# Scalar and PSUM operands in the GroupNorm chain, and new orders of the operations on four engines

**Profiler page.** One profiled execution on the slowest core, in us unless ns is written; L12 is line 12 of the kernel. 1 busy time (PEld: TensorE's weight loads), 2 busy tenths in 40 slices (PEclk: granted clock), 3 DMA queues, 4 the chain that ended last, 5 costly groups with the idle time before them and its releaser, 6 DMA issues.

```text
span 995.6 us, 22579 instructions
## 1 busy us (share of the span) xinstructions
PE 879.8 (88%) x8521; PEld 585.7 (59%) x8521; DVE 873.8 (88%) x1467; ACT 804.5 (81%) x2348; POOL 581.0 (58%) x413
## 2 busy tenths in 40 slices
PE   0557898989999998999999898999999899999987
PEld 0125666656666666666666565666666666666663
DVE  6889899999989998998999999998989989886556
ACT  2827797997979797997989797987879789888982
POOL 0303576575656576575567576575657657668660
PEclk9667998999989998998999999998989999999999
DMA  9360032242223233231324223232323111012113
GB/s 268 100 161 1 2 122 74 67 127 67 87 68 105 65 98 96 66 110 54 96 65 129 65 86 109 67 96 67 96 65 99 33 33 65 33 33 65 57 41 96
DMA packets 49021, 80.45 MB, mean 81 GB/s; under 512 B 11537, under 2 KB 11665, under 8 KB 48785
## 3 DMA queue, kind: packets, MB, share of 16 engines
q1 hardware_dynamic: 48912, 79.01, 26.1%
HBM read 40.45 MB, written 38.54 MB: 79 GB/s over the span
## 4 chain that ended last, share of the span: by engine, by line
DVE 46%; PE 33%; POOL 11%; ACT 6%; issue 3%; DMA 1%; SPq 1%; DVEq 0%; ACTq 0%
PE tm L534 8%; DVE z L1315 8%; DVE bn L1158 6%; POOL ge_lo L957 5%; POOL rs L949 5%; PE hl L443 5%; DVE bn L1089 4%; DVE X L1133 4%; PE tm L529 4%; PE tp L546 3%; ACT z L719 3%; DVE gsq_ch L1193 3%; PE hl L335 2%; PE hl L448 2%; DVE x_lo L1294 2%
## 5 line engine op out<-in xcount | busy, mean ns | idle before, releaser
L949 POOL TENSOR_TENSOR rs<-ssq,neg_half 128x4 f32<-128x4 f32 x196 | 220.4, 1126 | 282.2 <-ACT z L719 281.2
L719 ACT ACTIVATE z<-tm 128x194 f32<-128x194 f32 x784 | 249.8, 336 | 131.0 <-PE tm L534 129.0
L957 POOL TENSOR_TENSOR ge_lo<-ge,ge_hi 128x512 f16<-128x512 f32 (+1 forms) x190 | 325.3, 1731 | 31.9 <-ACT ge_hi L749 31.9
L1315 DVE TENSOR_TENSOR z<-tm,rs 128x768 f32<-128x768 f32 x196 | 186.2, 950 | 41.4 <-POOL rs L949 41.1
L731 ACT ACTIVATE ge<-tp,par 128x512 f32<-128x512 f32 x196 | 153.4, 783 | 16.8 <-PE tp L546 15.0
L719 ACT ACTIVATION_READ_ACCUMULATOR z<-tm 128x1 f32 x784 | 166.4, 212 | 0.1
L749 ACT ACTIVATE ge_hi<-ge 128x512 f16<-128x512 f32 (+1 forms) x190 | 160.2, 853 | 2.9
L546 PE MATMUL tp<-cst,z 128*128 128x128 f32 x784 | 127.0, 287 | 9.0 <-DVE z L1315 7.4
L546 PEld LDWEIGHTS tp<-cst,z 128*128 128x128 f32 x784 | 89.9, 147 | 32.7 <-DVE z L1315 18.3
L534 PE MATMUL tm<-w_hi,ge_hi 128*128 128x192 f16 x392 | 103.2, 263 | 0.0
L534 PE MATMUL tm<-w_hi,ge_lo 128*128 128x192 f16 x392 | 102.7, 262 | 0.0
(11 more groups left out here) (199 smaller groups left out, 2229.5 us busy)
## 6 DMA issues: line engine op xcount, KB each, us to landing
X<-x SPq DMA_DIRECT2D x48, 512.0 KB, 3.8
out<-X SPq DMA_DIRECT2D x48, 512.0 KB, 2.9
X<-x SPq DMA_DIRECT2D x96, 128.0 KB, 4.0
out<-X SPq DMA_DIRECT2D x96, 128.0 KB, 3.0
X<-weights SPq DMA_DIRECT2D x1, 1024.0 KB, 11.4
XL<-x SPq DMA_DIRECT2D x16, 32.0 KB, 3.2
out<-left SPq DMA_DIRECT2D x2, 256.0 KB, 3.1
cst<-consts SPq DMA_DIRECT2D x1, 320.0 KB, 5.9
```

The source lines that it names most:

```text
L719: last = nc.scalar.activation(z[n][:, 2 * h + k, i * TW:(i + 1) * TW], tm[h][:, i, k * TW:(k + 1) * TW], ACT.Square, scale=float(C) ** -0. ...
L949: nc.gpsimd.tensor_tensor(rs[n][:, 2 * h:2 * h + 2, :], ssq[n][:, 2 * h:2 * h + 2, :], neg_half[0:TT, 0:4].rearrange("p (i k) -> p i k", i=2),
L957: nc.gpsimd.tensor_tensor(ge_lo[n][:, g % 2, PART[h], :], ge[n][:, PART[h], :], ge_hi[n][:, g % 2, PART[h], :], ALU.subtract).then_inc(s_g ...
L1315: nc.vector.tensor_tensor(z[n][:, 2 * h:2 * h + 2, 0:2 * C].rearrange("p k (i o) -> p i k o", i=2), tm[h][:, :, 0:2 * TW].rearrange("p i ( ...
```

**Starting point.**

- median of 3 runs: 990.19 us (986.34 to 994.72)
- profiled execution, its own time: 997.34 us
- span of its profile: 995.6 us
- TensorE busy: 879.8 us (88%)
- VectorE busy: 873.8 us (88%)
- ScalarE busy: 804.5 us (81%)
- GpSimd busy: 581.0 us (58%)
- mean granted TensorE clock: 0.942

**Reference program.**

```python
x = x + conv0(_gn(x))                 # conv0: y = h @ Hadamard (256x256, cut to 192)
h = _gn(x)                            # 32 groups of 6 channels, eps 1e-5
h = einsum('bhwc,oc->bhwo', h, W1) + b1
h = gelu(_layernorm(h, g1, beta1))    # over the 192 channels, eps 1e-6
h = einsum('bhwc,oc->bhwo', h, W2) + b2
h = gelu(_layernorm(h, g2, beta2))
h = einsum('bhwc,oc->bhwo', h, W3) + b3
x = x + h
```

**Modification.** In the chain on VectorE, the subtraction of b3, the square of the channel means and its addition to the variances (two links before) are now tensor_scalar operations for each column (one link), with per-partition scalars. The group variance reads the group means and squares from PSUM beside one SBUF operand, and the PSUM bank is released after the subtraction and no longer after the copy. The two shifts are tensor_scalar operations. The chain on VectorE, cut to its core:

```diff
 
@@ -1187,13 +1187,16 @@
                     if ns.stop == 2:
 
                         joined()
-                        mark(nc.vector.tensor_tensor(gst[:, :, 0, 1], gst[:, :, 0, 1], b3, ALU.subtract))
+                        for k in range(2):
+                            last = nc.vector.tensor_scalar(gst[:, k, 0, 1:2], gst[:, k, 0, 1:2], b3[:, k:k + 1], None, ALU.subtract)
+                        mark(last)
                 elif stage == 2:
                     joined()
-                    mark(nc.vector.tensor_tensor(gsq_ch[:, ks, ns], gst[:, ks, 0, ns], gst[:, ks, 0, ns], ALU.mult))
-                elif stage == 3:
-                    joined()
-                    mark(nc.vector.tensor_tensor(gst[:, ks, 1, ns], gst[:, ks, 1, ns], gsq_ch[:, ks, ns], ALU.add))
+                    for k in range(2)[ks]:
+                        for n, q in images:
+                            mean = gst[:, k, 0, n:n + 1]
+                            last = nc.vector.tensor_scalar(gst[:, k, 1, n:n + 1], mean, mean, gst[:, k, 1, n:n + 1], ALU.mult, ALU.add)
+                    mark(last)
                 else:
                     if j == 1:
                         dve.wait_ge(s_acc, 4)
@@ -1215,14 +1218,16 @@
                     reads = reads_before(j) + 1
                     dve.wait_ge(s_gred, reads)
                     nc.vector.tensor_copy(gmu[:, :, :].rearrange("p s (k n) -> p k s n", k=2),
-                                          gp[:, 0:8].rearrange("p (k s n) -> p k s n", k=2, s=2)).then_inc(s_gread, 1)
-                    dve.wait_ge(s_gread, reads)
-                    mark(nc.vector.tensor_tensor(gsq[:, :], gmu[:, 0, :], gmu[:, 0, :], ALU.mult))
+                                          gp[:, 0:8].rearrange("p (k s n) -> p k s n", k=2, s=2)).then_inc(s_gmu, 1)
+                    dve.wait_ge(s_gmu, j + 1)
+                    mark(nc.vector.tensor_tensor(gsq[:, :].rearrange("p (k n) -> p k n", k=2), gp[:, 0:8].rearrange("p (k s n) -> p k s n", k=2, s=2)[:, :, 0, :],
+                                                 gmu[:, 0, :].rearrange("p (k n) -> p k n", k=2), ALU.mult))
                 elif stage == 1:
                     joined()
-                    mark(nc.vector.tensor_tensor(gvar[:, :], gmu[:, 1, :], gsq[:, :], ALU.subtract))
+                    nc.vector.tensor_tensor(gvar[:, :].rearrange("p (k n) -> p k n", k=2), gp[:, 0:8].rearrange("p (k s n) -> p k s n", k=2, s=2)[:, :, 1, :],
+                                                 gsq[:, :].rearrange("p (k n) -> p k n", k=2), ALU.subtract).then_inc(s_gread, 1)
                 else:
-                    joined()
+                    dve.wait_ge(s_gread, reads_before(j) + 1)
                     nc.vector.tensor_scalar(gvar[:, :], gvar[:, :], 0.0, GN_EPS, ALU.max, ALU.add).then_inc(s_gvar, 1)
 
             def gn2_shift(j):
@@ -1233,11 +1238,8 @@
                 q = chain_images(j)[1]
                 dve.wait_ge(s_grs, j + 1)
                 for k in range(2):
-                    last = nc.vector.scalar_tensor_tensor(out=gshift2[:, k, 2 * q:2 * q + 2],
-                                                          in0=gmu[:, 0, 2 * k + 1:2 * k + 2].to_broadcast([128, 2]),
-                                                          scalar=b3[:, k:k + 1],
-                                                          in1=scale2(q, k).to_broadcast([128, 2]),
-                                                          op0=ALU.add, op1=ALU.mult)
+                    last = nc.vector.tensor_scalar(gshift2[:, k, 2 * q:2 * q + 2], gmu[:, 0, 2 * k + 1:2 * k + 2].to_broadcast([128, 2]),
+                                                   b3[:, k:k + 1], scale2(q, k), ALU.add, ALU.mult)
                 last.then_inc(s_gshift[1], 1)
 
             def gn1_shift(j, stage):
@@ -1249,7 +1251,7 @@
                 if stage == 0:
                     dve.wait_ge(s_grs, j + 1)
                     for k, rows in ((0, slice(0, 128)), (1, slice(0, 64))):
-                        last = nc.vector.tensor_tensor(gshift1[rows, k:k + 1], gmu[rows, 0, 2 * k:2 * k + 1], scale1(q, k)[rows], ALU.mult)
+                        last = nc.vector.tensor_scalar(gshift1[rows, k:k + 1], gmu[rows, 0, 2 * k:2 * k + 1], scale1(q, k)[rows], None, ALU.mult)
                     mark(last)
```

The chain acts only where `chain_at(g)` is an image, in `step_norm` and at times in `last`; elsewhere its calls are empty. The orders of all steps are new on TensorE, ScalarE, GpSimd and VectorE. VectorE, the repeated steps and `last`:

```diff
             def step(g):
@@ -1389,12 +1390,12 @@
                 scaled_lo(h_unit(g + 1), 0)
                 normalise(g, 0, 1)
                 stats_x1(h_unit(g), 1)
-                scaled_left_lo(h_unit(g + 1))
                 final_ab(g - 2)
                 x1_split_lo(unit_at(g + 1), 0)
                 normalise(g - 1, 1, 0)
                 x1_split_lo(unit_at(g + 1), 2)
                 scaled_lo(h_unit(g + 1), 2)
+                scaled_left_lo(h_unit(g + 1))
                 normalise(g - 1, 1, 1)
                 final_c(g - 2)
                 stats_x1(h_unit(g), 2)
@@ -1405,17 +1406,17 @@
                 residual(h_unit(g), 0)
                 normalise(g, 0, 0)
                 stats_x1(h_unit(g), 0)
-                split_left_lo(g)
                 residual(h_unit(g), 2)
                 stats_part(g, 2)
                 residual_left(h_unit(g))
+                split_left_lo(g)
                 normalise(g, 0, 1)
                 scaled_lo(h_unit(g + 1), 0)
+                final_ab(g - 2)
+                x1_split_lo(unit_at(g + 1), 0)
+                normalise(g - 1, 1, 0)
+                x1_split_lo(unit_at(g + 1), 2)
                 scaled_lo(h_unit(g + 1), 2)
-                final_ab(g - 2)
-                normalise(g - 1, 1, 0)
-                x1_split_lo(unit_at(g + 1), 0)
-                x1_split_lo(unit_at(g + 1), 2)
                 final_c(g - 2)
                 normalise(g - 1, 1, 1)
                 stats_x1(h_unit(g), 1)
@@ -1423,69 +1424,67 @@
                 gn_stats(chain_at(g + 1), 0)
 
             def step_norm(g):
+                residual(h_unit(g), 0)
                 gn_stats(chain_at(g), 1)
-                residual(h_unit(g), 0)
                 stats_part(g, 0)
                 gn_stats(chain_at(g), 2)
-                stats_x1(h_unit(g), 0)
                 stats_part(g, 1)
-                gn_stats(chain_at(g), 3)
                 stats_part(g, 2)
                 gn_stats(chain_at(g), 4)
                 normalise(g, 0, 0)
+                stats_x1(h_unit(g), 0)
+                residual(h_unit(g), 2)
+                scaled_lo(h_unit(g + 1), 0)
                 gn_var(chain_at(g), 0)
                 gn_var(chain_at(g), 1)
-                residual(h_unit(g), 2)
                 gn_var(chain_at(g), 2)
-                scaled_lo(h_unit(g + 1), 0)
+                scaled_lo(h_unit(g + 1), 2)
+                normalise(g, 0, 1)
                 gn2_shift(chain_at(g))
                 gn1_shift(chain_at(g), 0)
-                normalise(g, 0, 1)
-                scaled_lo(h_unit(g + 1), 2)
+                final_ab(g - 2)
                 normalise(g - 1, 1, 0)
                 gn1_shift(chain_at(g), 1)
-                final_ab(g - 2)
                 x1_split_lo(unit_at(g + 1), 0)
                 gn1_shift(chain_at(g), 2)
                 gn_w1_bias(chain_at(g), 0)
+                x1_split_lo(unit_at(g + 1), 2)
                 gn_w1_bias(chain_at(g), 1)
-                x1_split_lo(unit_at(g + 1), 2)
                 gn_w1_bias(chain_at(g), 2)
+                stats_x1(h_unit(g), 1)
                 gn_h_bias(chain_at(g))
+                stats_x1(h_unit(g), 2)
                 normalise(g - 1, 1, 1)
                 final_c(g - 2)
-                stats_x1(h_unit(g), 1)
-                stats_x1(h_unit(g), 2)
 
             def last(g):
                 gn_stats(chain_at(g), 1)
                 gn_stats(chain_at(g), 2)
-                gn_stats(chain_at(g), 3)
                 gn_stats(chain_at(g), 4)
                 normalise(g, 0, 0)
                 gn_var(chain_at(g), 0)
                 gn_var(chain_at(g), 1)
                 gn_var(chain_at(g), 2)
                 normalise(g, 0, 1)
+                gn2_shift(chain_at(g))
                 split_left_lo(g)
                 final_ab(g - 2)
-                gn2_shift(chain_at(g))
                 normalise(g - 1, 1, 0)
                 x1_split_lo(unit_at(g + 1), 0)
                 gn_w1_bias(chain_at(g), 0)
                 gn_w1_bias(chain_at(g), 1)
                 x1_split_lo(unit_at(g + 1), 2)
                 gn_w1_bias(chain_at(g), 2)
+                final_c(g - 2)
                 normalise(g - 1, 1, 1)
-                final_c(g - 2)
 
```

TensorE, the repeated steps:

```diff
             def step(g):
                 group(g, 0, 0)
+                h_left(h_unit(g))
                 transposes(g - 2, 1, 1)
                 h_ab(h_unit(g))
                 group(g, 0, 1)
                 gn_means(chain_at(g))
                 h_c(h_unit(g))
                 group(g - 1, 1, 0)
-                h_left(h_unit(g))
-                transposes(g, 0, 0)
-                l3_ab(g - 2)
-                group(g - 1, 1, 1)
```

(115 more changed lines are left out.)

51 lines of the change are left out of this document (23 added, 28 removed).

**Predicted.** The prediction took VectorE as the bound, with TensorE close behind. About 20 us less from the chain's operations and 8 from the orders, with 10 taken back, summed to about 972 us, range 957 to 988.

**Outcome.** The kernel now needs 5.2% less time.

The kernel after takes 939.63 us (938.71 to 941.58, 4 runs); the kernel before took 992.46 us beside it. The ratio is 0.9477, 95% interval 0.9424 to 0.953: 5.2% faster, 52.8 us, where 18 us had been forecast.

The account below looks back on a forecast made before the run.

Parts of the forecast that it names:

- the sum: Whole run: about 20 us less from the operations, 8 less from the orders, 10 taken back, giving about 972 us.
- VectorE sets the pace, "nearly without a gap": Middle of the run: VectorE, busy 93.15 to 95.48 us of each 100, runs nearly gapless in an image's 55.5 us.
- The held square goes: VectorE's chain: gsq_ch, 2.07 us under GpSimd's subtraction, goes; 1.5 us less per steady image, about 20 us in all.
- the estimate of 0.5 to 0.7: VectorE's chain: the four tensor_scalars replacing the square and its follower take 0.5 to 0.7 us, issued back to back.
- The orders add 8 us, and 10 are taken back: New orders: filling the grstd wait gains 8 us; moved two-tile operations meeting GpSimd and TensorE's small slack cost 10 us.
- The first term: VectorE's second shift, now behind a normalise: the 0.90 us grstd wait is filled, up to 14 us, 8 counted.
- What was taken back: 10 us, for two-tile operations (xs_lo, x1_lo) moved where GpSimd may be in the way, and TensorE's small slack.
- TensorE "has only about 6.5 us in 100 to give": Middle of the run: TensorE, busy 92.88 to 93.23 of 100, is close behind VectorE; part of the 10 us taken back.
- The way to the other side: Large splits held 1 us under GpSimd's subtractions, twice per step, eat all the gain: 1,000 us; slower given 0.07.

**Why the prediction was wrong.**

The direction was right, the size was not: 972 us was forecast, with 957 to 988 as the range, and 939.63 us was measured. The main cause is that the new orders, which the sum put at a net loss of 2 us, carry the larger part. The old operations in the new orders took 951.3 us, 45 us less than before, and the new operations in the old orders 968.2 us, 28 us less.

**VectorE sets the pace, "nearly without a gap".** VectorE is the pacing engine, but it did have gaps: between 200 and 700 us it idled 33.2 us, 3.6 us in each image, and 6.5 us after. The forecast read "busy 93 to 95 of 100" as full, and thus left no room for orders to gain. Of the 4 us that each image got shorter (56.5 to 52.5), 2.9 were idle time and 1.1 busy time. The two traces differ by 57.7 us in span, of which 6.6 were won before the fifth chain, 49.1 between the fifth and the last, and 2.0 behind it.

**The held square goes.** The forecast took 1.5 us per image off VectorE, as the square of the channel means would be held no more. This was right in kind. The operation took 2 us for four elements because GpSimd's subtraction, which reads two SBUF tensors, held it: with the subtractions replaced by fills, which read nothing, it took 0.153 us in the median, and inside a fill. (The 0.144 us named as the time with nothing beside it is of a square that began 0.02 us ahead of such a subtraction; squares with nothing beside them took 0.161.) But the new operations alone took only 0.7 us off (52.9 to 52.2). The four small ones in its place take 0.73 us, near the estimate of 0.5 to 0.7; the last tensor_scalar of the statistics, of four elements, is now held in the old orders (median 0.579 us, where it was 0.229), and the shifts, which the sum left out, take 0.86 us per image where they took 0.63. Yet the time fell by 28 us and not by 20: VectorE's idle time fell too, by 0.8 us per image, and the granted clock rose from 0.96 to 0.98.

**What was not in the sum: the clock.** TensorE waits for the held chain, 1.8 us at the longest, and comes out of the wait at a lower clock: 0.78 and 0.54 in the two windows of 5 us at one chain. Eight matmuls of no use in that gap, with the chain and its hold as they were, took 20 us off the kernel before and raised the granted clock from 0.96 to 1.00. In the kernel after TensorE waits for the statistics 0.4 us at the longest and the granted clock is 1.00 from 200 to 700, so this cost is gone with the gap. Either half of the change shortens that wait, from 1.7 us per chain to 0.9. It may be why the two don't add up (28 + 45 against 53), but that stays open: in the traces the gains per image do add up, 1.5 and 2.6 us against 4.0.

**The orders add 8 us, and 10 are taken back.** This is the step that failed. The first term was right: VectorE's wait of 0.90 us for GpSimd's power is gone in every image. But it was one of six waits, 8.1 of the 33.2 us. Those for the normalise's rstd, the bias product and the group means (6.8, 5.5 and 5.1 us) went with the new orders alone, and that for the products of layer 3 (3.2 us; 9.4 with the new orders alone) went when orders and operations were both new. What was taken back, holds on the large splits, is real and small: the third block of xs_lo is held for 2.89 - 2.44 = 0.45 us more per image, and left_lo, the low parts of the leftover, which the forecast left open, is held no more (0.91 to 0.24 us per image).

**TensorE "has only about 6.5 us in 100 to give".** Its rows give 6.8 to 7.1. It did not bound: it is busy 96 of 100 now. Part of its busy time before was matmuls at the half clock.

**The way to the other side** was that GpSimd's subtractions would hold the large splits for 1 us, twice per step, up to 1,000 us. It did not come about, but it is near. With GpSimd's old order alone put back, so that one subtraction and one small operation change places in two of three steps, the kernel takes 997.8 us, no faster than the one before; with VectorE's alone, 975.3 us; with both, 963.0 us. TensorE's new order is worth nothing (940.7 us with the old one), ScalarE's about 11 us. So what makes the new orders good is that VectorE's two-operand operations and GpSimd's subtractions fit (with the old orders of both put back VectorE is busy 52.2 us per image, as with the old orders of all four engines), and that VectorE's waits are filled.

Open is why the images of the second half are slower by about 1 us in most of these kernels (52.0 and then 52.9 us in the kernel after), and which part of the 6.6 us gained before the fifth chain (112.8 us before, 106.2 after) comes from which order of the ramp; neither was tried. Nor was the reading from PSUM, with the later release of its bank, tried by itself.

**What to carry to other kernels.**

Look at the duration of tiny VectorE operations: the one of four elements that took 2 us here was held by GpSimd, and as one-element operations with per-partition scalars it wasn't. An engine at 93% still idles 7%: list all its waits, and count what a wait of TensorE costs again in clock behind it, before orders are put at zero. Orders of two engines that hold each other are one choice; test a new order of one only together with the other's, and over many periods, since a small shift can start a slower rhythm.

**What was not expected of the hardware.**

A tensor_scalar of one SBUF tensor is held too when it has two or four elements (0.210 to 1.41 us, with the third block of xs_lo moved early), and not when it has one (0.194 to 0.215 us in 56 of them at the same place, 48 of which lie wholly inside an operation of GpSimd that reads two SBUF tensors, and 0.256 to 0.275 us in 63 of another). The Trainium skill's page "SBUF — State Buffer" (SBUF: two separate sides) says that VectorE operations with two SBUF inputs (against a GpSimd operation that reads SBUF) or in a mode that uses two ports share an exclusive lock with GpSimd. The traces agree for the two inputs, for the fills, and for the tensor_scalar of two or four elements if that mode is taken; that one element is free is not said on that page and is shown here.

The hold goes both ways. GpSimd's power -1/2 of the group variances, four elements, line 942 of both kernels, over the run, before and then after:

```profile
L942 POOL TENSOR_TENSOR grstd<-gvar,neg_half x19: 999/1972/1973, 19.9 to 904.2; 128x4 f32<-128x4 f32 x19
```

```profile
L942 POOL TENSOR_TENSOR grstd<-gvar,neg_half x19: 1006/1439/1440, 20.4 to 848.5; 128x4 f32<-128x4 f32 x19
```

It takes 1.0 us alone (0.999 to 1.016). In one chain of the kernel before it began at 566.48, 0.17 us behind the start of VectorE's large split of xs (566.31 to 567.59, two SBUF tensors of 1024 elements), and took 1.97; in the kernel after it meets the small split (512 elements) and takes 1.44. That is 0.5 us of the chain. VectorE's order around it makes the difference: it is 1.97 us again with VectorE's old order of the chain's step alone put back, and 1.44 with the new orders and the old operations.
